# Attention factors computed at the end of the stage in front, degree counted in layer two, h scaled in quarters

## What was changed

The factors' code becomes a class `Factors`, whose parts are called by each engine at the end of `masks_and_nodes0` and of `nodes2`; `row_shifts` is empty. In `masks_and_nodes0` the statistics of the last batch are taken as its parts of h are kept, two calls of `affine` (gamma and beta) and a copy of mask tiles move, and the stores of the last two batches stand around the store of the rows. The degree count moves from the end of `masks_and_nodes0` to the start of `nodes2`. In `gat_attention` h_scaled counts quarters of h.

```diff
@@ -102,6 +102,91 @@
 NORM_STEPS = 7
+class Factors:
...
+        self.span_done, self.exponents, self.factors = s.sem("span_done"), s.sem("exponents"), s.sem("factors")
+        self.rows_turned, self.rows_kept, self.rows_stored = s.sem("rows_turned"), s.sem("rows_kept"), s.sem("rows_stored")
+    def vector(self, nc, dve, keep):
+        s1, s2, by_batch = keep["s1"], keep["s2"], [P, B, T]
+        nc.vector.tensor_reduce(self.ext[:, 0:B], s2[:], AX.X, ALU.max).then_inc(self.ext_done, 1)
+        nc.vector.tensor_reduce(self.ext[:, B:2 * B], s2[:], AX.X, ALU.min, negate=True).then_inc(self.ext_done, 1)
+        dve.wait_ge(self.ext_turned, 1)
+        nc.vector.tensor_reduce(self.ext_col, self.ext_ps, AX.X, ALU.max).then_inc(self.diag_done, 1)
+        dve.wait_ge(self.diag_done, 1)
+        nc.vector.tensor_scalar(self.ext_diag, keep["ident"][0:2 * B, 0:2 * B], self.ext_col, None, ALU.mult).then_inc(self.diag_done, 1)
+        dve.wait_ge(self.spread, 1)
+        nc.vector.tensor_copy(self.ext_all, self.all_ps).then_inc(self.span_done, 1)
+        dve.wait_ge(self.span_done, 1)
+        top = self.ext_all[:, 0:B].unsqueeze(2).to_broadcast(by_batch)
+        nc.vector.tensor_tensor(self.span, self.ext_all[:, 0:B], self.ext_all[:, B:2 * B], ALU.add).then_inc(self.span_done, 1)
+        nc.vector.tensor_tensor(self.own, s1[:], top, ALU.add).then_inc(self.span_done, 1)
+        nc.vector.tensor_tensor(self.other, s2[:], top, ALU.subtract).then_inc(self.span_done, 1)
+        dve.wait_ge(self.span_done, 3)
+        nc.vector.tensor_scalar(self.low, self.span, -self.CENTRE, None, ALU.mult).then_inc(self.span_done, 1)
+        nc.vector.tensor_scalar(self.high, self.span, self.HEAD, None, ALU.mult).then_inc(self.span_done, 1)
+        nc.vector.scalar_tensor_tensor(out=self.own, in0=self.own, scalar=0.0, in1=self.span.unsqueeze(2).to_broadcast(by_batch),
+                                       op0=ALU.max, op1=ALU.min).then_inc(self.span_done, 1)
+        dve.wait_ge(self.span_done, 7)
+        low, high = self.low.unsqueeze(2).to_broadcast(by_batch), self.high.unsqueeze(2).to_broadcast(by_batch)
+        nc.vector.scalar_tensor_tensor(out=self.own_e, in0=self.own, scalar=1.0 - SLOPE, in1=low,
+                                       op0=ALU.mult, op1=ALU.add).then_inc(self.exponents, 1)
+        nc.vector.scalar_tensor_tensor(out=self.other_e, in0=self.other, scalar=SLOPE - 1.0, in1=low,
+                                       op0=ALU.mult, op1=ALU.add).then_inc(self.exponents, 1)
+        nc.vector.tensor_tensor(self.value_e, self.other, high, ALU.add).then_inc(self.exponents, 1)
+    def vector_rows(self, nc, dve):
+        dve.wait_ge(self.rows_turned, 1)
+        nc.vector.tensor_copy(self.rows, self.rows_ps).then_inc(self.rows_kept, 1)
+    def scalar(self, nc, act, keep):
+        act.wait_ge(self.exponents, 1)
+        nc.scalar.activation(self.factor, self.own_e, ACT.Exp).then_inc(self.factors, 1)
+        act.wait_ge(self.exponents, 2)
+        nc.scalar.activation(keep["s2_08"][:], self.other_e, ACT.Exp).then_inc(self.factors, 1)
+        act.wait_ge(self.exponents, 3)
+        nc.scalar.activation(keep["s2_02"][:], self.value_e, ACT.Exp).then_inc(self.factors, 1)
+    def tensor(self, nc, pe, keep):
+        pe.wait_ge(self.ext_done, 2)
+        nc.tensor.transpose(self.ext_ps, self.ext, keep["ident"][:]).then_inc(self.ext_turned, 1)
+        pe.wait_ge(self.diag_done, 2)
+        nc.tensor.matmul(self.all_ps, self.ones, self.ext_diag, start=True, stop=True).then_inc(self.spread, 1)
+        pe.wait_ge(self.factors, 1)
+        nc.tensor.transpose(self.rows_ps, self.factor.rearrange("p b t -> p (b t)"), keep["ident"][:]).then_inc(self.rows_turned, 1)
+    def sync(self, sp, io):
+        sp.wait_ge(self.rows_kept, 1)
+        sp.dma_start(io["u_rows"].rearrange("b (t p) -> (b t) p", p=P), self.rows).then_inc(self.rows_stored, 16)
@@ -247,10 +332,13 @@
                 turn(b, b % 2, b // 2)
             for a in range(2):
                 store_mbias(B - 1, a)
+            store_h(B - 2)
+            fs.sync(sp, io)
             store_h(B - 1)
             for k in range(2):
                 sp.wait_ge(mbias_stored[k], 16 * B)
             sp.wait_ge(h_stored, 16 * B)
+            sp.wait_ge(fs.rows_stored, 16)
         @block.gpsimd
         def _(pool):
@@ -311,9 +400,11 @@
                 base = b * CHAIN_H
                 square, ssq, var = tmp_h[:, 0, :], tmp_h[:, 1, :], tmp_h[:, 3, :]
-                dve.wait_ge(h0_kept, TH * (b + 1) + 2)
-                for t in range(T):
-                    ins = nc.vector.bn_stats(st_h[:, t, :], h0[k][:, t, 0:F])
+                for n in range(TH):
+                    if last(b) or n == 0:
+                        dve.wait_ge(h0_kept, TH * b + (n + 1 if last(b) else TH) + 2)
+                    for t in THREES[n]:
+                        ins = nc.vector.bn_stats(st_h[:, t, :], h0[k][:, t, 0:F])
                 ins.then_inc(chain_h, 1)
@@ -392,12 +483,14 @@
                     stats_x(b + 2, k, half + 1)
                 if not last(b):
                     mask(b + 1, 1)
+                else:
+                    affine(b - 2)
                 if not first(b):
                     scores(b - 1, 1 - k)
                 if not late(b):
                     shift_of_x(b + 2)
-                if not first(b):
-                    affine(b - 1)
+                    if not first(b):
+                        affine(b - 1)
             stats_x(0, 0, 0)
             mask(0, 0)
@@ -410,13 +503,11 @@
             batches(dve, turn)
             stats_h(B - 1, 1)
             scores(B - 1, 1)
+            dve.wait_ge(scores_kept, 2 * B)
+            fs.vector(nc, dve, keep)
+            affine(B - 2)
+            fs.vector_rows(nc, dve)
             affine(B - 1)
-            dve.wait_ge(counted, 1)
-            nc.vector.tensor_scalar(keep["has_deg"][:], pj_ps[:, 0, 0:T], 0.0, None, ALU.is_gt)
-            nc.vector.tensor_scalar(deg[:], pj_ps[:, 0, 0:T], 1.0, None, ALU.max).then_inc(counted, 1)
-            dve.wait_ge(counted, 2)
-            nc.vector.reciprocal(keep["rdeg"][:], deg[:])
         @block.scalar
         def _(act):
@@ -469,13 +560,18 @@
                 keep_hT(b, 3)
                 ahead(2)
                 keep_h0(b, k, 3)
-                keep_mask(b, 0)
+                if not last(b):
+                    keep_mask(b, 0)
                 keep_h0(b, k, 4)
                 ahead(3)
                 keep_h0(b, k, 5)
-                keep_mask(b, 1)
-                if not first(b):
+                if last(b):
                     norm_h(b - 1, 1 - k)
+                    keep_mask(b, 0)
+                else:
+                    keep_mask(b, 1)
+                    if not first(b):
+                        norm_h(b - 1, 1 - k)
             act.sem_inc(mt_kept, 2)
             act.sem_inc(hT_kept, 2)
@@ -491,6 +587,8 @@
                 norm_x(0, 0, q)
             batches(act, turn)
             norm_h(B - 1, 1)
+            fs.scalar(nc, act, keep)
+            keep_mask(B - 1, 1)
         @block.tensor
         def _(pe):
...
@@ -542,111 +640,17 @@
             nc.tensor.transpose(tp_ps[0:96, 0, 0:P], nb_parts[:].rearrange("p k t -> p (k t)"), keep["ident"][:]).then_inc(nb_turned, 1)
             turn_mask(0, 0)
             turn_mask(0, 1)
-            pe.wait_ge(consts_ready, 6)
+            pe.wait_ge(consts_ready, 7)
             pe.wait_ge(scale_ready, 1)
             pe.wait_ge(w_ready, 3)
             pe.wait_ge(nb_ready, 1)
             batches(pe, turn)
-            pe.wait_ge(mt_kept, 2 * B + 2)
-            pe.wait_ge(h0_kept, TH * B + 2)
-            for it in range(T):
-                for jt in range(T):
-                    mm = nc.tensor.matmul(pj_ps[:, 0, it:it + 1], keep["mask_t"][:, jt, it * P:(it + 1) * P], ones[:, 0:1],
-                                          start=(jt == 0), stop=(jt == T - 1))
-            mm.then_inc(counted, 1)
+            fs.tensor(nc, pe, keep)
...
@@ -795,7 +799,8 @@
                 act.wait_ge(value_kept, b + 1)
                 for t in range(T):
                     last = nc.scalar.activation(hv[:, k, t, :], h[:, k, t, :], ACT.Copy, scale=value[:, k, t:t + 1])
-                last.then_inc(h_scaled, 1)
+                    if t % 4 == 3:
+                        last.then_inc(h_scaled, 1)
             def exp_y(n):
                 act.wait_ge(drained, n + 1 + 2)
@@ -829,8 +834,8 @@
             with pe.Fori(0, B // 2) as i:
                 for g in range(STEPS):
                     k, half, jt = g // (2 * T), g // T % 2, g % T
-                    if g % (2 * T) == 0:
-                        pe.wait_ge(h_scaled, 2 * i + k + 1)
+                    if g % (2 * T) < T and jt % 4 == 0:
+                        pe.wait_ge(h_scaled, 4 * (2 * i + k) + jt // 4 + 1)
                     if jt == 0:
                         pe.wait_ge(drained, 4 * i + g // T + 1)
```

(73 more changed lines are left out.)

## What the kernel has to compute

```python
def L0(x, adj):                       # x already normalised and cut at 0
    x = x * node_weights + node_bias + x
    h = layernorm(x @ W) * gamma + beta
    s1, s2 = h @ a1, h @ a2
    e = leaky_relu(s1[:, :, None] + s2[:, None, :], 0.2)
    attention = softmax(where(adj > 0, e, NEG_INF))
    return elu(attention @ h + h)
# L1: attention of four heads with q, k, v and an output projection
def L2(x, adj):
    deg = sum(adj > 0, axis=-1)
    agg = (adj > 0) @ x / maximum(deg, 1)
    neigh = where(deg > 0, agg @ W_neigh + b_neigh, 0)
    return relu(x @ W_self + b_self + neigh)
def L3(x, adj):                       # as L0, without layernorm, bias, elu
    h = x @ W
    e = leaky_relu(h @ a_src [:, :, None] + h @ a_dst [:, None, :], 0.2)
    return softmax(where(adj == 0, -1e9, e)) @ h
for L in (L0, L1, L2, L3):
    x = x + L(maximum(layernorm(x), 0), adj)
```

## Baseline

| | |
|---|---|
| time, median of 3 runs | 3748.92 us (3747.92 to 3750.82) |
| profiled execution, its own time | 3749.33 us |
| profiled execution, span | 3747.2 us |
| TensorE busy | 3452.9 us (92%) |
| VectorE busy | 3114.5 us (83%) |
| ScalarE busy | 1724.5 us (46%) |
| GpSimd busy | 1771.8 us (47%) |
| h_nodes store, issue to landing (median) | 4.2 us |

### One profiled run, no edit

How to read it: one execution, slowest core, us unless ns; L and a number is a source line. 1 busy time by engine, 2 the same in 40 slices (tenths; PEclk the granted TensorE clock), 3 DMA queues, 4 the chain that set the end, 5 groups by cost and what they waited for, 6 DMA issues and landing times. The chain is left out here.

```text
span 3747.2 us, 60296 instructions
## 1 busy us (share of the span) xinstructions
PE 3452.9 (92%) x21147; PEld 1823.3 (49%) x21147; DVE 3114.5 (83%) x7053; ACT 1724.5 (46%) x3546; POOL 1771.8 (47%) x828
## 2 busy tenths in 40 slices
PE   5759999784999999999999999999996999699999
PEld 4659999651111111111111111111115999599999
DVE  6768888666999999999999999999965776477777
ACT  7811111371666666666666666666662444300100
POOL 2300000110888888888888888888891111000000
PEclk8779999895999999999999999999998999899999
DMA  6521221255011000111001110111003332211220
GB/s 233 187 103 59 84 85 52 92 230 195 5 28 28 28 19 16 28 28 28 10 23 29 28 28 5 28 28 29 5 5 103 114 113 80 112 48 52 91 79 30
DMA packets 59727, 240.72 MB, mean 64 GB/s; under 512 B 11696, under 2 KB 14128, under 8 KB 45232
## 3 DMA queue, kind: packets, MB, share of 16 engines
q1 hardware_dynamic: 59440, 236.91, 18.3%
HBM read 151.80 MB, written 85.07 MB: 63 GB/s over the span
## 5 line engine op out<-in xcount | busy, mean ns | idle before, releaser
L1337 POOL TENSOR_TENSOR a_w<-a_w,keep_mask_t 128x1024 f32<-128x1024 f32 x768 | 1632.4, 2151 | 353.6 <-ACT a_w L1322 353.6
L1322 ACT ACTIVATE a_w<-a_sc_ps 128x512 f32<-128x512 f32 x2048 | 1111.4, 595 | 780.8 <-PE a_sc_ps L1239 779.1
L1271 DVE CUSTOM_DVE_ANT_0 a_mx_ps<-a_mx_ps,a_mbias 128x512 f32<-128x512 f32 x2056 | 1352.5, 719 | 84.5 <-PE a_mx_ps L1196 71.6
L1212 PE MATMUL a_o_ps<-a_w,a_v 128*33 128x512 f32 x4096 | 1079.6, 605 | 7.2 <-POOL a_w L1337 7.0
L839 PE MATMUL g_acc<-g_hv,g_w 128*128 128x129 f32 x8192 | 923.6, 276 | 36.4 <-DVE g_w L776 24.0
L839 PEld LDWEIGHTS g_acc<-g_hv,g_w 128*128 128x128 f32 x8192 | 922.1, 193 | 38.1 <-DVE g_w L776 38.1
L776 DVE SCALAR_TENSOR_TENSOR g_w<-g_row,keep_s,keep_mask_t 128x1024 f32<-128x1024 f32 x512 | 647.2, 1282 | 202.6 <-PE g_acc L839 182.9
L1239 PE MATMUL a_sc_ps<-a_qs,a_ks 97*128 97x512 f16 x2048 | 622.1, 385 | 0.3
L1196 PEld LDWEIGHTS a_mx_ps<-a_ks,a_qs 32*128 32x128 f16 x2056 | 92.1, 91 | 850.1 <-DVE a_mx L1271 455.6
L1284 DVE TENSOR_TENSOR a_w<-a_w,keep_mask_t 128x1024 f32<-128x1024 f32 x256 | 460.7, 1800 | 28.4 <-ACT a_w L1322 28.4
L1196 PE MATMUL a_mx_ps<-a_ks,a_qs 32*128 32x512 f16 x2056 | 395.6, 392 | 52.8 <-DVE a_mx L1271 33.9
(11 more groups left out here) (198 smaller groups left out, 2163.3 us busy)
## 6 DMA issues: line engine op xcount, KB each, us to landing
h_nodes<-p_h SPq DMA_DIRECT2D x16, 1032.0 KB, 4.2
g_h<-h_nodes SPq DMA_DIRECT2D x16, 1032.0 KB, 6.2
p_adj_in<-in_adj SPq DMA_DIRECT2D x16, 1024.0 KB, 8.3
g_row<-u_rows SPq DMA_DIRECT2D x32, 512.0 KB, 7.4
p_x<-x SPq DMA_DIRECT2D x16, 1024.0 KB, 8.9
v<-p_v SPq DMA_DIRECT2D x8, 1056.0 KB, 6.9
a_v<-v SPq DMA_DIRECT2D x16, 528.0 KB, 3.6
p_x<-in_x SPq DMA_DIRECT2D x8, 1024.0 KB, 4.9
```

Of the source, the lines that this page charges most:

```text
L1212: mm = nc.tensor.matmul(o_ps[2 * HD * a:2 * HD * a + HD + 1, c % 2, :], v[u][:, jt, a, :], w[:, g % PB, a, :], start=(jt == 0), stop=(jt = ...
L1271: last = nc.vector.tensor_tensor_reduce(out=mx_ps[:, buf, a, :], in0=mx_ps[:, buf, a, :], in1=mbias[:, t, kc * BANK:(kc + 1) * BANK], scal ...
L1322: nc.scalar.activation(w[:, g % PB, a], sc_ps[:, n % SB], ACT.Exp, scale=SCALE).then_inc(exp_done, 1)
L1337: nc.gpsimd.tensor_tensor(w[:, g % PB], w[:, g % PB], keep["mask_t"][:, jt, c * BANK:(c + 1) * BANK].unsqueeze(1).to_broadcast([P, 2, BANK ...
```

## Expected

Attention stages stay bound by TensorE; the change acts on short serial stretches between them, where TensorE and VectorE mostly wait. Terms -4.0 - 7.9 - 2.6 + 0.6 = -13.9 us take 3748.9 to 3735.0 us, range 3730.0 to 3741.0.

## Timing with the edit

About level: a run takes 0.4% less time than it did.

The changed kernel takes 3734.2 us (median of 5 runs, 3732.08 to 3736.63) against 3748.92 us before (5 runs, 3747.4 to 3753.51): 14.7 us less, ratio 0.996 with a 95% interval of 0.9947 to 0.9973. The profiled execution has a span of 3730.3 us against 3747.2 us.

A forecast was written before the change was run, and what follows sets the result against it.

The forecast's parts named there:

- The factors at layer three: End of layer two: factors run under the landing of the last h store instead of waiting 4.15 us; 4.0 us less.
- The end of layer zero: Layer zero's end: the separate factor stage goes (6.9 us) and h's last store comes 1.0 us earlier; together 7.9 us less.
- the stage's 6.9 us: Separate factor stage, from its first reduction to the first load of the attention behind it; all 6.9 us go at layer zero.
- The chain that the step gave: Layer zero's end: VectorE does factors, then batch 6's affine; ScalarE's scaling of batch 7 waits, so last store only 1.0 us earlier.
- The quarters: Start of both attentions: TensorE's first product no longer waits for all scaled h; 1.4 and about 1.2, together 2.6 us less.
- The count in layer two: Start of layer two: 6.99 us degree count ends 1.2 us after the spread's former start; spread may run faster; plus 0.6 us.
- The forecast's way to a slower kernel: Count at half rate (7 us more), last h store delayed 8 us or more, quarters hidden: about 3757 us; chance slower 0.02.

## Afterwards

### Why the prediction was right

The time forecast was 3735.0 us, and 3734.2 us was measured. The main cause is two waits taken off the path. The factors of the softmax no longer have a stage of their own behind the landing of h's last store, and the last statistics of layer zero come earlier. Together they bring the first load of the first attention forward by 8.1 us (220.21 to 212.10), and that of the second attention by another 4.4 us. With the factors put back in their own stage, and all else of the change kept, the kernel took 3740.99 us, 6.8 us more; with the old order of layer zero's last batches put back instead, it took 3738.0 us, 3.8 us more.

- **The factors at layer three, forecast 4.0 us.** The step said that they would run under the landing of h's last store. From the last scores to the first load it is 6.82 us instead of 11.26: 4.4 us.
- **The end of layer zero, forecast 7.9 us.** The step said that the stage's 6.9 us would go in full, and that the new order would bring the last store only 1.0 us forward, since VectorE does the factors ahead of batch 6's affine. The store came 1.3 us earlier and the load 8.1 us. The chain that the step gave was tested by moving that affine ahead of the last scores: the load came another 7.1 us earlier, and the kernel took 3728.74 us. The forecast 1.0 us met the measured 1.3 closer than one pair of traces can tell, since the same code reached that store up to 0.9 us apart in two kernels; the mechanism is what the moved affine shows. How the 8.1 us are shared is less simple than "6.9 from the stage, 1.0 from the order": with the order alone the load came 7.1 us earlier, with the factors' place alone 5.3 us. Each takes away much of what the other could have given, because the factors occupy VectorE just where the new order had made room.
- **The quarters, forecast 2.6 us.** The releaser of the first product had been the scaled h, and it is now the first weights. The two starts came 1.8 and 1.6 us closer to the first load. With the quarters undone the kernel took 3738.64 us, 4.4 us more, and the starts were 1.7 and 2.4 us later. The gain is kept to the end of both attentions: less its three passages between the loop's iterations, where now and then 2 us are lost, the first takes 390.6 to 391.4 us in the five kernels with quarters and 392.5 and 393.1 in the two without, and the second 481.8 to 484.2 against 485.2 and 485.4.
- **The count in layer two, forecast plus 0.6 us. This term was mis-sized.** The step took the count as the unbroken 6.99 us of layer zero, ending 1.2 us after the spread of the sums had begun, and hoped for a faster spread. In layer two the count took 9.5 us from its first to its last product, with 2.3 us of issue in the middle (8.5 to 8.6 us with 1.3 to 1.4 us of issue in three other kernels that count there, 9.3 with 2.1 in the fourth), and the spread of the attention's sums behind it was no faster at its start: 3.76 us for its first four records against 3.75. From the stage's start to the last scores the five kernels with the count in layer two, the changed one among them, take 429.7 to 430.7 us, mean 430.1; the kernel before and the one with the count back take 427.1 and 428.5, mean 427.8. That makes about plus 2.3 us, from two kernels on one side that differ by 1.4 themselves, and 3.1 us in the pair of traces before and after. With the count back in layer zero's stage the kernel took 3734.87 us, so the time itself does not show this cost.

The sum of what the two traces show at these places is -8.11 -4.44 -3.34 +3.07 = -12.8 us (the -3.34 are the quarters in both attentions), against -13.9 forecast and -14.7 between the medians. The two traces differ by 16.9 us. Another 3.5 us of that lie in the stretch from the first product to layer two's start (2593.1 before, 2589.6 after), whose code the change hardly touches. The five other kernels took 2592.3 to 2593.4 us there, all five with most of the change in place, so it belongs to that one execution and not to the change; its cause stays open. The last 0.6 us is the second attention behind its first product.

That the forecast lay within 1 us of the measured time is therefore partly luck: by the traces of before and after the count cost 2.5 us more than forecast, the other terms gave 1.4 us more, and the rest is within the scatter of the runs.

The forecast's way to a slower kernel, about 3757 us, was added up without the 4.0 us of layer three: a count at half rate (+7) and a store 8 us late (+8), against 6.9 and 4.0 us saved and the 0.6 for the count added, give 3753.6. Neither happened. The count was stretched by at most 2.5 us against its 6.99, and the store came 1.3 us earlier.

### What to carry to other kernels

A small chain that needs only early results should run while the last store lands, not in a stage behind it; what it saves is read from the time between the last result it needs and the next stage's first load. But look at what stands behind it on each in-order engine: here 4 us of factor work ahead of a 4.6 us affine, on which the other engine's scaling waited, took back 5.8 of the 7.1 us by which the earlier start alone had advanced the store, and moving one call brought 7.1 us at the next load. Two changes that shorten the same wait do not add, so price them together.

### What the runs showed of the hardware

- GpSimd's power of 128 x 16 numbers took 2.90 us with VectorE idle and 5.00 us where VectorE had just begun a product of two SBUF tensors (2.29 us); it was longer by about that instruction. VectorE's own next instruction, started while GpSimd was still at work, took its usual 2.29 us. The Trainium skill, "SBUF — State Buffer", section "Who interferes with whom", says that a VectorE instruction with two SBUF inputs contends with a GpSimd instruction that reads SBUF, and that issue order decides who blocks. The trace agrees for GpSimd behind VectorE (5.00 against 2.90 us); in the other direction, VectorE's product issued while GpSimd was at work, no blocking shows (2.29 us either way).
- Products with one column: 256 of them took 6.99 us at layer zero (27.3 ns each) without a break, and in layer two they came in two runs with 1.3 to 2.3 us of issue between, in all five kernels that count there. In each of the five the profile has one 16 KB packet of the instruction queue beside the break: it starts 0.9 to 1.7 us before the break (0.4 in one kernel), takes 1.1 to 1.9 us, and the products go on 1.2 to 1.5 us after its end. The two kernels without the count in layer two have no such packet in this stretch. So TensorE probably waited for its instructions. That is not shown: the profile does not tell whose instructions a packet holds, no experiment tested it, and two such packets during layer zero's count, before the change, went with no break. The break fell also in the time when many loads had just been issued, as the windows of the changed kernel show (busy of PE, PEld, DVE, ACT, POOL, then the granted clock, the DMA share and GB/s); whether the loads slowed the packet was not tested.

```profile
2810.40:2815.10 4.70, 4.69 (x171) 4.64 (x171) 2.64 (x2) 0.00 (x0) 0.00 (x0) 0.50 0.60 171
2815.10:2817.40 2.30, 0.03 (x2) 0.00 (x0) 2.16 (x7) 0.00 (x0) 0.00 (x0) 0.50 0.97 383
2817.47:2819.80 2.33, 2.33 (x86) 2.33 (x86) 0.77 (x3) 0.00 (x0) 0.00 (x0) 0.50 0.96 371
```

- The granted clock was 0.50 (1.2 GHz) through the count in layer two, and 0.50 still in the 3.3 us of the spread behind it (2820.0 to 2823.3), as it was without the count (2829.6 to 2833.1 before): the earlier work of TensorE did not bring the clock up for it. At layer zero, before the change, the granted clock was 0.95 ahead of the count (178.0 to 183.3, TensorE busy for 1.85 us of it) and 0.50 during the count (183.37 to 190.3, TensorE busy all through). The first attention's first 3.8 us in the changed kernel ran at 0.55 on average and in full from then on. The fifth weights could start 3.8 us behind the first product, and 3.9 us before the change, so the earlier start neither gained nor lost there.
